# Energy steps: the products back to the features as one-pass records of split operands

### Which function is being tuned?

```python
B, N, D = (8, 256, 192)        # B is 2 in this case
H, Y = (12, 64)
M = 768
STEPS = 12
ALPHA = 0.1
BETA = 1.0 / np.sqrt(Y)

def _energy(g, wq, wk, xi):
    q = jnp.einsum('hyd,bnd->bhny', wq, g)
    k = jnp.einsum('hyd,bnd->bhny', wk, g)
    logits = BETA * jnp.einsum('bhmy,bhny->bhmn', k, q)
    e_att = -(1.0 / BETA) * jnp.sum(jax.scipy.special.logsumexp(logits, axis=2))
    hid = jnp.einsum('md,bnd->bnm', xi, g)
    e_hn = -0.5 * jnp.sum(jnp.square(jax.nn.relu(hid)))
    return e_att + e_hn
_energy_grad = jax.grad(_energy)

def step(x, _):
    g = _layer_norm(x, ln_gamma, ln_beta)
    grad = _energy_grad(g, wq, wk, xi)
    return (x - ALPHA * grad, None)
x, _ = lax.scan(step, x, None, length=STEPS)
```

### What does the change do?

The three sources of the products back (dq, dk, mem) and their weights are split into a high float32r part and the low rest. For each token block and column block, one wide record multiplies the high source with [high weight | low weight] (384 columns), and one narrow record multiplies the low source with the high weight (192 columns). The last column block of dq and dk stays plain fp32 and goes to a bank of its own. VectorE makes the low parts (in `take_out` and `mem_lo`), and adds three pieces to x for each token block where it added one. The split of the weights is made once at the start of the stage. The probabilities share room with the weights as loaded.

```diff
+LAST = EC - 1
+LAST_BANKS = (0, 1, 3, 4)
...
# TensorE
                     def make(p):
                         kind, c = ITEMS[p]
                         pe.wait_ge(item_out, n * NITEMS + held_before(p) + 1)
+                        if ITEMS[held_before(p)][0] == "mem":
+                            pe.wait_ge(mem_lo_ready, n * EC + ITEMS[held_before(p)][1] + 1)
...
-                    def back(t, lot, src, c, start=False, stop=False):
-                        return pe.matmul(ps[:, 2 + t, 0:D], lhsT=src[:, c, t * P:(t + 1) * P], rhs=wr[:, lot, c, :],
-                                         start=start, stop=stop)
+                    def back(t, lot, c, start=False, stop=False):
+                        at = slice(t * P, (t + 1) * P)
+                        pe.matmul(ps[:, 2 + t, 0:2 * D], lhsT=src_hi[:, lot, c, at], rhs=wr_s[:, lot, c, :, :].rearrange("p k d -> p (k d)"),
+                                  start=start, stop=False)
+                        return pe.matmul(ps[:, 2 + t, 0:D], lhsT=src_lo[lot][:, c, at], rhs=wr_s[:, lot, c, 0, :],
+                                         start=False, stop=stop)
+
+                    def back_last(t):
+                        if t >= 2:
+                            pe.wait_ge(grad_added, n * T + t)
+                        for k in range(2):
+                            last = pe.matmul(ps[:, LAST_BANKS[t], 0:D], lhsT=last_qk[:, k, t * P:(t + 1) * P], rhs=wr_last[:, k, :],
+                                             start=(k == 0), stop=(k == 1))
+                        last.then_inc(grad_product, 1)
...
-                        for c in range(EC):
+                        for c in range(LAST):
                             pe.wait_ge(dq_ready, n * EC + c + 1)
-                            back(t, 0, dqT, c)
+                            back(t, 0, c)
                             pe.wait_ge(dk_ready, n * EC + c + 1)
-                            last = back(t, 1, dkT, c, stop=(c == EC - 1))
-                        last.then_inc(grad_product, 1)
+                            last = back(t, 1, c, stop=(c == LAST - 1))
+                        last.then_inc(wide_product, 1)
+                        pe.wait_ge(dq_ready, n * EC + EC)
+                        pe.wait_ge(dk_ready, n * EC + EC)
+                        back_last(t)
...
# ScalarE
+                act.wait_ge(wr_in, 3 * 16)
+                for k in range(2):
+                    act.copy(wr_last[:, k, :], wr[:, k, LAST, :])
+                for lot in range(3):
+                    act.copy(wr_s[:, lot, :, 0, :], wr[:, lot, :, :]).then_inc(wr_hi_ready, 1)
...
-                            act.mul(dqT[:, c, :], ps[:, OUT_Q, :], 1.0 / BETA).then_inc(dq_ready, 1)
+                            act.mul(src_hi[:, 0, c, :], ps[:, OUT_Q, :], 1.0 / BETA).then_inc(dq_hi_ready, 1)
...
# VectorE
+                for lot in range(3):
+                    dve.wait_ge(wr_hi_ready, lot + 1)
+                    dve.tensor_tensor(wr_s[:, lot, :, 1, :], wr[:, lot, :, :], wr_s[:, lot, :, 0, :].bitcast(fp32),
+                                      ALU.subtract).then_inc(wr_lo_ready, 1)
...
+                    def take_out(c):
+                        dve.wait_ge(pair_done, n * PAIRS + 2 * c + 2)
+                        dve.tensor_copy(src_hi[:, 1, c, :], ps[:, OUT_K, :])
+                        dve.wait_ge(dq_hi_ready, n * LAST + c + 1)
+                        dve.scalar_tensor_tensor(out=src_lo[0][:, c, :], in0=ps[:, OUT_Q, :], scalar=1.0 / BETA,
+                                                 in1=src_hi[:, 0, c, :].bitcast(fp32), op0=ALU.mult, op1=ALU.subtract).then_inc(dq_ready, 1)
+                        dve.drain()
+                        dve.tensor_tensor(src_lo[1][:, c, :], ps[:, OUT_K, :], src_hi[:, 1, c, :].bitcast(fp32),
+                                          ALU.subtract).then_inc(dk_ready, 1)
+
+                    def mem_lo(c):
+                        p = ITEMS.index(("mem", c))
+                        dve.wait_ge(item_out, n * NITEMS + p + 1)
+                        dve.scalar_tensor_tensor(out=src_lo[2][:, c, :], in0=ps[:, ITEM_BANK[p], :], scalar=0.0,
+                                                 in1=src_hi[:, 2, c, :].bitcast(fp32), op0=ALU.max, op1=ALU.subtract).then_inc(mem_lo_ready, 1)
+
+                    for kind, c in ITEMS_OF[-1]:
+                        if kind == "mem":
+                            mem_lo(c)
                     for slot in range(SLOTS_W):
                         w = slot
                         if slot >= 4 and slot % 2 == 0:
-                            c = slot // 2 - 2
-                            dve.wait_ge(pair_done, n * PAIRS + 2 * c + 2)
-                            dve.tensor_copy(dkT[:, c, :], ps[:, OUT_K, :]).then_inc(dk_ready, 1)
+                            take_out(slot // 2 - 2)
...
+                        for kind, c in ITEMS_OF[slot]:
+                            if kind == "mem":
+                                mem_lo(c)
...
                     for t in range(T):
                         if t == T - 1:
                             g_parts(0, n + 1)
+                        dve.wait_ge(wide_product, n * T + t + 1)
+                        for part in range(2):
+                            last = dve.scalar_tensor_tensor(out=x[:, t, :], in0=ps[:, 2 + t, part * D:(part + 1) * D], scalar=ALPHA, in1=x[:, t, :],
+                                                            op0=ALU.mult, op1=ALU.add)
+                            dve.drain()
                         dve.wait_ge(grad_product, n * T + t + 1)
-                        dve.scalar_tensor_tensor(out=x[:, t, :], in0=ps[:, 2 + t, 0:D], scalar=ALPHA, in1=x[:, t, :],
-                                                 op0=ALU.mult, op1=ALU.add)
+                        dve.scalar_tensor_tensor(out=x[:, t, :], in0=ps[:, LAST_BANKS[t], 0:D], scalar=ALPHA, in1=x[:, t, :],
+                                                 op0=ALU.mult, op1=ALU.add).then_inc(grad_added, 1)
```

More of the change, by code:

```diff
@@ L1287 @@
 QK_BUFS = 3
+PROBS, PROB_TS = 6, 4
+LAST = EC - 1
+LAST_BANKS = (0, 1, 3, 4)
 ITEMS_OF = {-1: [("q", 0), ("k", 0), ("q", 1), ("k", 1), ("q_tok", 0), ("mem", 0), ("mem", 1), ("mem", 2)]}
@@ L1311, in __init__ @@
     def __init__(self, nc, ctx):
+        self.big_at = -(-nc.sbuf_base // 32) * 32
         self.big = ctx.enter_context(nc.sbuf_tensor("en_big", [P, 3 * EC * NT], fp32))
@@ L1315, in __init__ @@
         self.spare = self.big[:, DJ * 3 * EM:]
-        self.wr = ctx.enter_context(nc.sbuf_tensor("en_wr", [P, 3, EMC, D], fp32))
+        self.room = ctx.enter_context(nc.sbuf_tensor("en_room", [P, (PROBS + PROB_TS) * TB * SEQ], fp32))
+        self.wr = self.room[:, 0:3 * EMC * D].rearrange("p (k c d) -> p k c d", k=3, c=EMC)
         self.ln = ctx.enter_context(nc.sbuf_tensor("en_ln", [P, DJ, 2], fp32))
@@ L1368, in energy_stage @@
         g = sb("en_g", [P, 2, NT])
-        big, w_s, wr, ln = weights.big, weights.split, weights.wr, weights.ln
+        w_s, wr, ln = weights.split, weights.wr, weights.ln
+        wr_s = sb("en_wr_s", [P, 3, EMC, 2, D], f32r)
+        wr_last = sb("en_wr_last", [P, 2, D])
+        last_qk = sb("en_last_qk", [P, 2, NT])
+        src_hi = nc.alloc_sbuf_tensor_at("en_src_hi", [P, 3, EC, NT], f32r, offset=weights.big_at)
+        src_lo = [sb(f"en_src_lo{i}", [P, EC - (i < 2), NT], f32r) for i in range(3)]
         x = s.u
@@ L1375, in energy_stage @@
         kn = sb("en_kn", [P, 3, T, P])
-        dqT, dkT, memT = (big[:, i * EC * NT:(i + 1) * EC * NT].rearrange("p (c n) -> p c n", c=EC) for i in range(3))
         neg_max = sb("en_neg_max", [P, 6, TB])
         row_sum = sb("en_row_sum", [P, 6, TB])
-        prob = [sb(f"en_prob{i}", [P, TB, SEQ]) for i in range(6)]
-        probT = [sb(f"en_probT{i}", [P, TB, SEQ]) for i in range(4)]
+        in_room = [weights.room[:, i * TB * SEQ:(i + 1) * TB * SEQ].rearrange("p (i n) -> p i n", i=TB) for i in range(PROBS + PROB_TS)]
+        prob, probT = in_room[0:PROBS], in_room[PROBS:]
         ps = s.ps
@@ L1402, in energy_stage @@
         pair_done = sem("en_pair_done")
+        wr_hi_ready, wr_lo_ready = sem("en_wr_hi_ready"), sem("en_wr_lo_ready")
+        dq_hi_ready, mem_lo_ready = sem("en_dq_hi_ready"), sem("en_mem_lo_ready")
         dq_ready, dk_ready = sem("en_dq_ready"), sem("en_dk_ready")
+        wide_product = sem("en_wide_product")
         grad_product = sem("en_grad_product")
+        grad_added = sem("en_grad_added")
         def half_of(h):
@@ L1425, in _ @@
             def _(pe):
-                pe.wait_ge(wr_in, 3 * 16)
                 def transpose_y(h, n):
@@ L1513, in combine @@
                         last.then_inc(pair_done, 1)
-                    def back(t, lot, src, c, start=False, stop=False):
-                        return pe.matmul(ps[:, 2 + t, 0:D], lhsT=src[:, c, t * P:(t + 1) * P], rhs=wr[:, lot, c, :],
-                                         start=start, stop=stop)
```

(16 more changed lines are left out.)

### What did one profiled run look like?

One profiled execution on the slowest core, in us unless ns is written; L12 is line 12 of the kernel. 1 busy time (PEld: TensorE's weight loads), 2 busy tenths in 40 slices (PEclk: granted clock), 3 DMA queues, 4 the chain that ended last, 5 costly groups with the idle time before them and its releaser, 6 DMA issues. The chain is left out here.

```text
span 1964.6 us, 35737 instructions
## 1 busy us (share of the span) xinstructions
PE 1863.8 (95%) x12525; PEld 1481.7 (75%) x12526; DVE 894.5 (46%) x2274; ACT 867.5 (44%) x2320; POOL 138.6 (7%) x238
## 2 busy tenths in 40 slices
PE   7998998899987999999999999999999999999898
PEld 6775666699975787868686868687878777777877
DVE  3444896421145445353636363535453535454511
ACT  2222542111125646473737373737374746555011
POOL 1000000244420000000000000000000000000000
PEclk9998999899998999999999999999999999999887
DMA  4101105899930000000000000000000000000421
GB/s 158 73 0 45 38 28 123 212 235 241 246 91 1 2 1 0 1 0 1 0 1 0 1 0 1 0 1 0 0 1 0 1 0 1 0 1 0 97 75 30
DMA packets 59862, 83.77 MB, mean 43 GB/s; under 512 B 7150, under 2 KB 43622, under 8 KB 59638
## 3 DMA queue, kind: packets, MB, share of 16 engines
q1 hardware_dynamic: 56118, 75.31, 14.7%
q0 software_dynamic: 3648, 7.48, 1.5%
HBM read 75.66 MB, written 7.11 MB: 42 GB/s over the span
## 5 line engine op out<-in xcount | busy, mean ns | idle before, releaser
L1607 ACT ACTIVATE en_prob<-ps,en_neg_max 128x256 f32<-128x256 f32 x576 | 265.5, 473 | 166.4 <-DVE en_neg_max L1691 166.4
L1516 PE MATMUL ps<-en_wr,en_big 128*128 128x192 f32 x1728 | 289.2, 327 | 0.0
L1516 PEld LDWEIGHTS ps<-en_wr,en_big 128*128 128x128 f32 x1728 | 279.9, 190 | 9.2 <-issue 9.2
L1691 DVE TENSOR_REDUCE en_neg_max<-ps 128x2 f32<-128x512 f32 x288 | 185.4, 686 | 213.7 <-PE ps L1481 213.7
L1447 PE MATMUL ps<-en_g_hi,en_w_s 128*128 128x512 f32 (+1 forms) x792 | 214.4, 379 | 11.7 <-ACT en_g_hi L1578 10.9
L1699 DVE TENSOR_SCALAR en_prob<-en_prob,en_row_sum 128x256 f32<-128x256 f32 x576 | 177.4, 350 | 22.2
L1481 PE MATMUL ps<-en_k,en_q 64*128 64x256 f32 x1152 | 171.6, 403 | 3.6 <-ACT en_prob L1607 2.6
L1578 ACT ACTIVATE en_g_hi<-ps,en_ln 128x256 fp32r<-128x256 f32 x75 | 39.6, 562 | 271.2 <-PE ps L1433 250.8
L1632 ACT COPY en_probT<-ps 128x512 f32<-128x512 f32 x288 | 158.6, 620 | 0.0
L1506 PE MATMUL ps<-en_prob,en_qn 128*64 128x256 f32 x1152 | 156.1, 392 | 0.0
L1481 PEld LDWEIGHTS ps<-en_k,en_q 64*128 64x128 f32 x1152 | 102.5, 186 | 70.2 <-issue 45.8
(11 more groups left out here) (323 smaller groups left out, 2457.9 us busy)
## 6 DMA issues: line engine op xcount, KB each, us to landing
moe_w_room<-in_moe_w_gu SPq DMA_DIRECT2D x27, 696.0 KB, 5.2
sw_w<-in_sw_w SPq DMA_DIRECT2D x16, 576.0 KB, 4.4
en_big<-in_moe_w_d SPq DMA_DIRECT2D x27, 336.0 KB
moe_w_gu<-in_moe_w_gu SPq DMA_DIRECT2D x9, 696.0 KB, 5.9
patches<-in_patches SPq DMA_DIRECT2D x4, 1024.0 KB, 7.6
mb_c_all<-c_rows SPq DMA_DIRECT2D x16, 256.0 KB, 3.3
moe_w_room<-in_moe_w_d SPq DMA_DIRECT2D x9, 336.0 KB
y_of_pair<-tok_zeros SPq DMA_DIRECT2D x1, 2688.0 KB
```

What stands on the lines that cost most here:

```text
L1516: return pe.matmul(ps[:, 2 + t, 0:D], lhsT=src[:, c, t * P:(t + 1) * P], rhs=wr[:, lot, c, :], start=start, stop=stop)
L1607: last = act.activation(prob[u][:, i, :], ps[:, 2 + r, i * SEQ:(i + 1) * SEQ], ACT.Exp, bias=neg_max[:, u, i:i + 1], accum_out=row_sum[:, ...
L1691: dve.tensor_reduce(neg_max[:, (2 * w + r) % 6, :], ps[:, 2 + r, :].rearrange("p (i m) -> p i m", i=TB), axis=AX.X, op=ALU.max, negate=Tru ...
```

### What were the times without the change?

| | |
|---|---|
| median of 3 runs | 1958.17 us |
| profiled execution | 1966.3 us, span 1964.6 us, mean granted clock 0.974 |
| energy steps in the span | 600 to 1832 us |
| TensorE busy | 1863.8 us (95%) |
| VectorE busy | 894.5 us (46%) |
| ScalarE busy | 867.5 us (44%) |
| products back (L1516) on TensorE | 1728 records of 128x192, 289.2 us busy |
| VectorE's idle time ahead of the gradient add (L1707), until L1516 | 146.6 us |

### What did the forecast say?

TensorE was taken to bound the energy steps, with VectorE nearly even at a step's end. 2.5 us gained and about 2.5 lost in each of 12 steps, plus some 2 us once, gave 1960 us, range 1936 to 1986.

### Faster or slower?

New time over old: 1.0103, so slower.

The changed kernel took 1982.66 us (median of 4 runs, 1975.82 to 1986.29) against 1960.10 us (median of 4) before; the ratio is 1.0103, with a 95% interval of 1.0059 to 1.0147. Eight more runs, on another occasion and beside 17 of the kernel before, gave 1977.65 against 1963.51 us, a ratio of 1.0090 (1.0060 to 1.0121). So the change makes the kernel slower by about 1%. The predicted 1960 us was 22.7 us too low, inside the stated range, and "no change" was not what came out.

What follows compares the result with a forecast made beforehand.

Steps and rivals of the forecast that it cites:

- VectorE would set the end of a step: End stretch: per token block VectorE takes 3.2 to 3.3 us against about 3.3 on TensorE, so VectorE then sets the end.
- about 2.2 us: End of a step: gain from the next transposes beginning 22 to 23 us after the first product-back record instead of 24.9.
- 0.26 to 0.29: Products back on TensorE: estimated us for a wide and a narrow record together, against 0.33 for a full-precision product.
- The further 0.3 us: First token block of the memory product: a gain of 0.3 us besides that at the end of a step.
- the slots absorb the shift of the row maximum: Slots 4 to 8: maximum moves from 1177.61 to about 1179.3, next scores leave about that room, so little is lost.
- The feared 0.6 us: Slots 4, 6, 8, 10: unabsorbed VectorE passes cost 0.6 us each, 2.4 a step, 1989 us; slower by over 1%: 0.19.
- The 0.8 us at the start of a step: Start of a step: the three low parts of memory there push the first scores by about 0.8 us.
- For slots 10 to 12 the forecast was 1.5 us: Memory's low part at slot 10 pushes the maximum of slot 11 and the outputs behind it, some 1.5 us.
- Some 2 us for splitting the weights: Splitting the weights: a cost of some 2 us, paid once.

### Why was the prediction right and where it was wrong?

The forecast was 1960 us and no change, with a range of 1936 to 1986; measured were 1982.66 us and, in a second set, 1977.65, about 1% slower. The time lies in the range, but gain and loss do not cancel.

The main cause: the saving on TensorE is real but small, and VectorE's new work costs more than what is saved. With two of the three adds left out on VectorE the end of a step (last combination to the next transposes) took 24.67 us, against 26.76 before and 25.84 with the change, so TensorE alone would have saved at least 2.1 us there; 1.17 of it went into VectorE's adds. In the rest of a step another 1.59 us were lost to the low parts. Net that is 0.69 us a step, 8.3 us in twelve, and 2.6 us once for the split of the weights: 11 us, or 0.56%. With products of constants put into TensorE's waits (fillers), the clock stayed at its full level in every step of the trace from the second on, and the change measured 0.62% (0.39 to 0.84). With fillers in the kernel before too, the energy steps of the two traces differ by 11.3 us (1237.5 and 1226.3), 1.2 of it by the fillers themselves at the start of the stage. The rest of the measured 1% is not placed: TensorE's clock accounts for 1.5 us of it in the traces.

Point by point:

- That VectorE would set the end of a step was right: TensorE waited 1.41 us for VectorE's y ahead of the second half's transposes, and 0.35 us with the two adds left out. The gain of "about 2.2 us" there was the term that was mis-sized: it measured 0.92. A pair of records took 0.28 us, near the upper end of the 0.26 to 0.29 given; three of four token blocks stayed TensorE's at 3.50 us instead of 3.3; and VectorE's stretch behind them, the second part of g, two adds, the last add and the normalisation, came late as a whole: the next transposes began 23.96 us after the first product back behind the last combination, not 22 to 23. The further 0.3 us for the first token block of the memory product came (0.27).
- That the slots absorb the shift of the row maximum behind VectorE's two low parts of dq and dk was right for slots 4 and 6 and wrong for slot 8. There the maximum starts 2.21 us after the scores instead of 1.16, the scores of slot 9 wait for its exponentials and take 1.64 us instead of 1.14, and those of slot 10 come 0.49 us later (4.90 instead of 4.41). Without the low parts of dq and dk this was gone; without the memory's low part it stayed. The feared 0.6 us in each of slots 4, 6, 8 and 10 showed between the scores in one of them alone.
- The 0.8 us at the start of a step was right in size: 0.56 to the first scores and 0.16 in the first slot. Without the memory's low part both were as before.
- For slots 10 to 12 the forecast was 1.5 us and named the memory's low part. Measured were 0.65 us at the last combination (0.38 net of what the shorter memory product gains), and it takes the low parts of dq and dk with the memory's: without either the last combination was on time.
- Some 2 us for splitting the weights was right: 2.6.
- So a step gained 1.19 us where 2.5 were forecast, and lost 1.86 where about 2.5 were. Both terms were forecast too large, and the errors partly cancel, which is luck: with the losses as forecast a step would have been 1.3 us longer instead of 0.69.
- A term that the sum did not have is the clock: it took every step at full clock. In 3 of 11 steps of each trace of the change, and in 2 of 11 before, the clock was at its lower level at the start (a slow start), and such a step took 1.5 us more. With TensorE kept busy through its waits no step of the trace but the first fell out of 102.9 us. The mean clock of the runs points the same way: 0.971 over the eight runs of the second set where the kernel before had 0.977, and 0.977 with the fillers; the run at 0.963 took 1992.11 us, the one at 0.974 with the shortest time 1973.24. But a run's mean counts all stages, and the trace with fillers, 9.5 us shorter than the one without, owes only 3.6 us of that to the energy steps: behind them it took 127.7 instead of 137.2 us at a granted clock of 0.89 instead of 0.83, in code that is the same. How much of the runs' lower clock lies in the steps is not shown.

What stays open is how often the clock falls. The change with a wait of 0.35 us instead of 1.41 still had 5 slow starts in 11, and leaving out the low parts of dq and dk made a step 1.2 us shorter at full clock but gave 9 steps of 11 a slower start (mean clock 0.965), so that the time came down by only 0.3% (1.0090 to 1.0062).

### What carries over to other kernels?

When a product is split so that the engine that bounds a stage runs faster, write down beside it what each block of the result costs the engine that takes it out: here 0.04 us saved on each of 64 pairs met three low parts per column block and two adds per token block on the engine that was next in line. Count the end of an iteration by both engines, since a saving ends where the second one takes over, and look for the low-clock starts of each iteration in the trace: a few products of constants in the waits left a step at 102.88 us here and kept the clock in every step from the second on, so that the cost of the waits could be read without it. Compare the length of the changed stage between traces before that of the whole run: a stage whose code no edit touched took 127.7 to 137.2 us here.

### What did the runs show of the hardware that was not expected?

Shorter work did not mean a higher mean clock. The kernel before had 0.976 in the mean of 31 runs; the change without the memory's low part 0.966 and without those of dq and dk 0.965, though both waited less at the end of a step than the whole change (1.31 us against 1.41, mean clock 0.971). Their traces have 7 and 9 slow starts in 11 where the whole change has 3.

The time of single runs spreads more than the 8.3 us that the waits of the whole change add up to: by 16.6 us in the kernel before (1952.50 to 1969.09), by 15.4 without the memory's low part (1962.59 to 1977.98) and by 14.5 without those of dq and dk (1966.04 to 1980.58). In each of these sets the longest run has one of the lowest mean clocks (0.973, 0.961 and 0.960), the shortest one of the highest (0.981, 0.969 and 0.971).

The stage behind the energy steps, whose code is the same in all kernels, took 137.0 us in the trace of the kernel before at a granted clock of 0.82, and 127.7 us at 0.89 in that of the change with fillers. Why its clock differs was not tested.
